# A graph network kernel: the second layer's bases added in halves beside the first graph layer, and each tile turned between the products of the one in front

### Which function is being tuned?

```python
def rgcn_gate_layer(x, row, col, edge_type, basis, att, gate_w, root, bias):
    w = jnp.einsum('rb,bio->rio', att, basis)          # 2 relations, 30 bases of 512 x 512
    x_j = x[col]                                       # 20000 edges
    msgs = []
    for r in range(NUM_RELATIONS):
        gate = jax.nn.sigmoid(x_j @ gate_w[r, :, 0])
        msgs.append(gate[:, None] * x_j @ w[r])
    msg = jnp.where((edge_type == 0)[:, None], msgs[0], msgs[1])
    agg = jax.ops.segment_sum(msg, row, num_segments=x.shape[0])
    return agg + x @ root + bias
...
h = jax.nn.relu(rgcn_gate_layer(x, row, col, edge_type, basis1, att1, gate_w1, root1, bias1))
out = rgcn_gate_layer(h, row, col, edge_type, basis2, att2, gate_w2, root2, bias2)
```

### What was edited?

The sums of the second layer's bases leave the feed-forward layer. There `combine` now adds the first layer's 30 bases alone, with a ring of three buffers. The second layer's 30 bases are loaded by GpSimd's queue in 60 halves of 512 KB, behind its adjacency sums, into a ring of four buffers, and VectorE adds them between its evictions in the first graph layer: three halves ahead of each tile's root eviction, then four ahead of each of the first seven aggregation outputs and two ahead of the eighth. `wrel` is laid out so that the second layer's part lies behind the region of the second layer's adjacency slabs, and both first slabs load ahead.

The input rows of the first layer load by single tiles, and the first two load before the feed-forward layer has ended. In both layers the next tile's transposes stand between the two relation products of the tile in front. The second layer turns `x1` without the copy. The aggregation uses banks 4 and 7, its output in the second layer goes to `xroot`, and the next attention starts before the store of that output. The loops are unrolled.

```diff
-        wrel = qv[:, 0:8192].rearrange("p (l r k) -> p l r k", l=2, r=2)
+        WREL_B = 5100
+        wrel = qv[:, :].rearrange("p (l k) -> p l k", l=2)[:, :, 0:4096].rearrange("p l (r k) -> p l r k", r=2)
...
-        s_basis = [sem(f"basis_ring_{n}") for n in range(4)]
+        s_basis = [sem(f"basis_ring_{n}") for n in range(3)]
+        s_half = sem("half_bases_added")
+        HRING = 4
+        s_hload = [sem(f"half_basis_ring_{n}") for n in range(HRING)]
+        half_ring = [stage[:, 2024 + 1024 * n:3048 + 1024 * n] for n in range(HRING - 1)] + [ctx_flat[:, 0:1024]]
...
-        BLOCKS = 2 * BASES // PAIRS
-        BRING = 4
+        BLOCKS = BASES // PAIRS
+        BRING = 3
...
-                    gl, b = n // (BLOCKS // 2), n % (BLOCKS // 2)
                     sp.wait_ge(s_comb, i * (2 * BLOCKS) + 2 * n + 2)
                     sp.dma_start(wreg[:, n % BRING, :].rearrange("p (k n) -> p k n", k=KC),
-                                 a[f"L0_gnn_basis{gl + 1}"][ds(i * (BLOCKS // 2) + b, 1), :, :].rearrange("o (k p) n -> p (o k) n", p=128)
+                                 a["L0_gnn_basis1"][ds(i * BLOCKS + n, 1), :, :].rearrange("o (k p) n -> p (o k) n", p=128)
                                  ).then_inc(s_basis[n % BRING], 16)
...
             if l == 1:
-                dve.wait_ge(g_sem[1]["z"], 4 + 2 * TILES)
-                dve.wait_ge(g_sem[1]["st"], 16 + 16 * PAIRS)
+                dve.wait_ge(g_sem[1]["z"], 2 * TILES)
...
-                pe.wait_ge(g_sem[1]["out"], OUT_DONE)
+                pe.wait_ge(g_sem[1]["z"], 2 * TILES)
+                pe.wait_ge(g_sem[1]["r"], TILES)
+                pe.wait_ge(g_sem[1]["out"], 2 * TILES - 1)
...
-            with act.Fori(0, PAIRS - 1) as i:
+            pair(0, False)
+            if l == 1:
+                act.wait_ge(g_sem[1]["st"], 16 * PAIRS)
+            with act.Fori(1, PAIRS - 1) as i:
...
             g = g_sem[gl]
             if gl == 0:
                 sp.wait_ge(s_comb, COMB_DONE)
-                sp.wait_ge(m["hf"], 2 + 2 * TILES)
-                sp.wait_ge(s_xnw, 32)
             else:
-                sp.wait_ge(g_sem[0]["r"], 2 + TILES)
+                sp.wait_ge(g_sem[0]["r"], TILES)
             sp.dma_start(root_sb, a[f"L0_gnn_root{gl + 1}"].rearrange("(k p) n -> p k n", p=128)).then_inc(g["w"], 16)
             for r in range(RELS):
                 sp.dma_start(c_gate[:, :, r], a[f"L0_gnn_gate_w{gl + 1}"][r].rearrange("(k p) o -> p (k o)", p=128), allow_slow_non_contiguous=True).then_inc(g["w"], 16)
-            sp.dma_start(b_g, a[f"L0_gnn_bias{gl + 1}"].partition_broadcast(P)).then_inc(g["w"], 16)
             if gl == 0:
-                with sp.Fori(0, PAIRS) as i:
-                    sp.wait_ge(g["xT_pe"], i * 2 + 2)
-                    sp.dma_start(gx, tok(xn_d)[:, ds(i * 2, 2), :]).then_inc(g["x"], 16)
-            def load_slab(i, j):
-                flat = slabs[gl][:, j, :, :].rearrange("p c r -> p (c r)")
+                sp.wait_ge(s_xnw, 32)
+                sp.wait_ge(m["y2_pe"], KC + KC * PAIRS)
+                for t in range(2):
+                    sp.dma_start(gx[:, t, :], tok(xn_d)[:, t, :]).then_inc(s_gx[t], 16)
+                sp.wait_ge(m["hf"], 2 + 2 * TILES)
+            sp.dma_start(b_g, a[f"L0_gnn_bias{gl + 1}"].partition_broadcast(P)).then_inc(g["b"], 16)
+            if gl == 0:
+                for t in range(2, TILES):
+                    sp.wait_ge(g["xT_pe"], t - 1)
+                    sp.dma_start(gx[:, t % 2, :], tok(xn_d)[:, t, :]).then_inc(s_gx[t % 2], 16)
+            def load_slab(t):
+                flat = slabs[gl][:, t % 2, :, :].rearrange("p c r -> p (c r)")
                 for rows in ROWS:
-                    sp.dma_start(flat[rows, :], adj_t[ds(i * 2 + j, 1), rows, :].rearrange("o p n -> p (o n)")).then_inc(s_slab[gl][j], 16)
+                    sp.dma_start(flat[rows, :], adj_t[t, rows, :]).then_inc(s_slab[gl][t % 2], 16)
             if gl == 0:
                 sp.wait_ge(s_sum, 16 * SUMS)
-                load_slab(0, 0)
-                load_slab(0, 1)
...
+            load_slab(0)
+            load_slab(1)
+            if gl == 1:
+                sp.wait_ge(g["r"], TILES)
+                sp.wait_ge(g_sem[0]["agg"], TILES)
+                attn_loads_sp(sp, 1)
+            for t in range(2, TILES):
+                sp.wait_ge(g["agg"], t - 1)
+                load_slab(t)
...
+        def gcn_turn_pe(pe, gl, t):
+            g = g_sem[gl]
+            if gl == 0:
+                pe.wait_ge(s_gx[t % 2], 16 * (t // 2) + 16)
             else:
-                load_slab(0, 0)
-                sp.wait_ge(g["r"], 2 + TILES)
-                sp.wait_ge(g_sem[0]["agg"], 2 + TILES)
-                load_slab(0, 1)
-                attn_loads_sp(sp, 1)
-            sp.sem_inc(g["agg"], 2)
-            with sp.Fori(1, PAIRS) as i:
-                for j in range(2):
-                    sp.wait_ge(g["agg"], i * 2 + j + 1)
-                    load_slab(i, j)
-        def gcn_x_act(act, gl):
-            g = g_sem[gl]
-            with act.Fori(0, PAIRS) as i:
-                act.wait_ge(g["out"], i * 4 + 4)
-                act.dma_start(xin, tok(a["x"])[:, ds(i * 2, 2), :]).then_inc(g["xin"], 16)
-                act.wait_ge(g["out"], i * 4 + 8)
-                act.dma_start(tok(res_d)[:, ds(i * 2, 2), :], gx).then_inc(g["st"], 16)
+                pe.wait_ge(g_sem[0]["out"], 2 * t + 2)
+            if t >= 2:
+                pe.wait_ge(g["gt"], t - 1)
+            for k in range(KC):
+                rows = gx[:, t % 2, 128 * k:128 * k + 128] if gl == 0 else x1[:, t, 128 * k:128 * k + 128]
+                mm = nc.tensor.transpose(psum[t % 2][:, P * k:P * k + P], rows, ident[0:P, 0:P])
+            mm.then_inc(g["xT_pe"], 1)
         def gcn_pe(pe, gl):
             g = g_sem[gl]
-            pe.wait_ge(g["w"], 64)
-            pe.wait_ge(m["hf"], 2 + 2 * TILES)
-            pe.sem_inc(g["z"], 4)
-            pe.sem_inc(g["r"], 2)
-            with pe.Fori(0, PAIRS) as i:
-                pe.wait_ge(g["x"], (i + 1) * (16 if gl == 0 else 1))
-                for j in range(2):
-                    pe.wait_ge(g["gt"], i * 2 + j + 1)
+            pe.wait_ge(g["w"], 48)
+            if gl == 0:
+                pe.wait_ge(s_comb, COMB_DONE)
+                gcn_turn_pe(pe, 0, 0)
+            else:
+                pe.wait_ge(s_half, HALVES_DONE)
+            for t in range(TILES):
+                j = t % 2
+                pe.wait_ge(g["xT"], t + 1)
+                for k in range(KC):
+                    mm = nc.tensor.matmul(psum[j][0:P, 500:502], gx_t[:, j, P * k:P * k + P], c_gate[:, k, :], start=(k == 0), stop=(k == KC - 1))
+                mm.then_inc(g["gt_pe"], 1)
+                if gl == 0 and t == 1:
+                    pe.wait_ge(m["hf"], 2 + 2 * TILES)
+                for r in range(RELS):
+                    if t >= 2:
+                        pe.wait_ge(g["z"], 2 * (t - 2) + r + 1)
                     for k in range(KC):
-                        mm = nc.tensor.transpose(psum[j][:, P * k:P * k + P], gx[:, j, 128 * k:128 * k + 128], ident[0:P, 0:P])
-                    mm.then_inc(g["xT_pe"], 1)
-                for j in range(2):
-                    pe.wait_ge(g["xT"], i * 2 + j + 1)
-                    for k in range(KC):
-                        mm = nc.tensor.matmul(psum[j][0:P, 500:502], gx_t[:, j, P * k:P * k + P], c_gate[:, k, :], start=(k == 0), stop=(k == KC - 1))
-                    mm.then_inc(g["gt_pe"], 1)
-                    for r in range(RELS):
-                        pe.wait_ge(g["z"], i * 4 + 2 * j + r + 1)
-                        for k in range(KC):
-                            mm = nc.tensor.matmul(psum[2 + 3 * j + r][0:P, :], gx_t[:, j, P * k:P * k + P], wrel[:, gl, r, 512 * k:512 * k + 512],
-                                                  start=(k == 0), stop=(k == KC - 1))
-                        mm.then_inc(g["z_pe"], 1)
-                    pe.wait_ge(g["r"], i * 2 + j + 1)
-                    for k in range(KC):
-                        mm = nc.tensor.matmul(psum[4 + 3 * j][0:P, :], gx_t[:, j, P * k:P * k + P], root_sb[:, k, :], start=(k == 0), stop=(k == KC - 1))
+                        mm = nc.tensor.matmul(psum[2 + 3 * j + r][0:P, :], gx_t[:, j, P * k:P * k + P], wrel[:, gl, r, 512 * k:512 * k + 512],
+                                              start=(k == 0), stop=(k == KC - 1))
                     mm.then_inc(g["z_pe"], 1)
-            pe.wait_ge(g["z"], 4 + 2 * TILES)
-            pe.wait_ge(g["gt"], 2 + TILES)
-            pe.sem_inc(g["out"], 4)
-            with pe.Fori(0, PAIRS) as i:
-                for j in range(2):
-                    pe.wait_ge(s_slab[gl][j], i * 32 + 32)
-                    pe.wait_ge(g["out"], i * 4 + 2 * j + 1)
-                    for c in range(COLT):
```

(156 more changed lines are left out.)

2 lines of the change are left out of this document (removed).

### What does the profiler show before the change?

One profiled execution on the slowest core, in us unless ns is written; L12 is line 12 of the kernel. 1 busy time (PEld: TensorE's weight loads), 2 busy tenths in 40 slices (PEclk: granted clock), 3 DMA queues, 4 the chain that ended last, 5 costly groups with the idle time before them and its releaser, 6 DMA issues.

```text
span 3040.5 us, 27921 instructions
## 1 busy us (share of the span) xinstructions
PE 2645.5 (87%) x8756; PEld 1455.5 (48%) x8756; DVE 1529.6 (50%) x3729; ACT 701.9 (23%) x1525; POOL 1021.6 (34%) x833
## 2 busy tenths in 40 slices
PE   3998887999199999999898887898998999998877
PEld 2664555666044444444565545554454444443322
DVE  4556457999400000000225543357666676676664
ACT  1223222211021001100235222133233333322222
POOL 0006686666000000000000000055656665665665
PEclk9998998999699999999999998999999999999999
DMA  8911416777902230243000400088988988998898
GB/s 284 276 41 4 111 1 169 207 206 216 213 29 56 66 83 0 64 116 93 7 0 0 155 0 7 7 280 314 327 308 308 337 317 302 339 328 320 320 346 331
DMA packets 243106, 523.84 MB, mean 172 GB/s; under 512 B 98857, under 2 KB 99232, under 8 KB 238850
## 3 DMA queue, kind: packets, MB, share of 16 engines
q0 software_dynamic: 161392, 348.53, 34.6%
q1 hardware_dynamic: 79072, 169.12, 17.8%
q10 hardware_dynamic: 2550, 5.12, 0.5%
HBM read 489.51 MB, written 45.34 MB: 176 GB/s over the span
## 4 chain that ended last, share of the span: by engine, by line
PE 66%; DVE 14%; issue 7%; DMA 6%; ACT 3%; POOL 1%; SPq 1%; another core or an unknown queue 1%; DVEq 0%; ACTq 0%; POOLq 0%
PE bank L1256 13%; PE bank L1029 10%; PE bank L1014 5%; DVE qv L863 4%; PE bank L1236 4%; PE bank L1246 4%; PE bank L781 3%; PE bank L561 2%; PE bank L1193 2%; PE bank L1019 2%; PE bank L573 2%; PE bank L568 2%; PE bank L592 2%; PE bank L808 2%; PE bank L1205 2%
## 5 line engine op out<-in xcount | busy, mean ns | idle before, releaser
L1156 POOL MEMSET wreg<- 64x2048 f32 x2 | 3.6, 1802 | 1106.9 <-DVE h L711 1106.9
L1256 PE MATMUL bank<-qv,stage 125*125 125x512 f32 x640 | 340.2, 623 | 37.9 <-issue 15.7
L1337 ACT ACTIVATE stage<-ident,qv 125x125 f32<-125x125 f32 x640 | 246.4, 399 | 507.9 <-DVE qv L1490 175.1
L1490 DVE SCALAR_TENSOR_TENSOR qv<-qv 125x512 f32<-125x512 f32 x320 | 237.9, 750 | 152.6 <-DMA qv<-in_L_ffn_rows,qv 69.1
L863 DVE SCALAR_TENSOR_TENSOR qv<-wreg,att_b,qv 128x2048 f32<-128x2048 f32 x120 | 276.8, 2348 | 48.8 <-DMA wreg<-in_L_gnn_basis 42.3
L287 POOL DMA_INDIRECT adj<-e_cnt,e_idx x80 | 176.3, 2204 | 310.0 <-issue 273.6
L1162 POOL DMA_INDIRECT qv<-in_L_ffn_rows,qv x160 | 162.3, 1015 | 221.3 <-DVE qv L1432 113.0
L287 POOL DMA_INDIRECT adj_b<-e_cnt,e_idx x80 | 180.7, 2258 | 71.0 <-DMA adj<-e_cnt,e_idx 39.8
L1256 PEld LDWEIGHTS bank<-qv,stage 125*125 125x125 f32 x640 | 113.6, 193 | 184.0 <-issue 121.1
L1162 POOL DMA_INDIRECT qv<-in_L_ffn_rows,biasb x160 | 163.4, 1021 | 100.8 <-PE bank L1256 74.1
L1256 PE MATMUL bank<-big,stage 125*125 125x512 f32 x320 | 167.0, 617 | 13.3 <-issue 6.4
(11 more groups left out here) (222 smaller groups left out, 4167.6 us busy)
## 6 DMA issues: line engine op xcount, KB each, us to landing
wreg<-in_L_gnn_basis SPq DMA_DIRECT2D x60, 1024.0 KB
big<-in_L_mix_W SPq DMA_DIRECT2D x4, 4096.0 KB
adj<-adj_b POOLq DMA_DIRECT2D x9, 1328.1 KB, 40.9
adj<-wreg SPq DMA_DIRECT2D x5, 2187.5 KB
adj_b<-wreg SPq DMA_DIRECT2D x5, 2187.5 KB
wreg<-adj SPq DMA_DIRECT2D x10, 1093.8 KB
qv<-adj SPq DMA_DIRECT2D x10, 1093.8 KB
big<-cells_t SPq DMA_DIRECT2D x1, 10000.0 KB, 27.0
```

The source lines that it names most:

```text
L1256: nc.tensor.matmul(psum[7][0:P, :], diags[:, s % DRING, :], ring[s % RING][0:P, DIM:ROW], start=(s == 0), stop=(s == SLOTS - 1), skip_grou ...
L1337: nc.scalar.activation(diags[:, s % DRING, :], ident[0:P, 0:P], ACT.Relu, scale=inner[:, s:s + 1]).then_inc(p_diag, 1)
L1490: nc.vector.scalar_tensor_tensor(ring[s % RING][0:P, 0:DIM], ring[s % RING][0:P, 0:DIM], probs_of[t % 2].rearrange("p h k -> p (h k)")[:, ...
```

### What were the times without the change?

| what | value |
|---|---|
| median of 3 runs | 3040.56 us (3040.13 to 3047.05) |
| the profiled execution: its time, its span | 3042.31 us, 3040.5 us |
| PE (TensorE) busy | 2645.5 us, 87% of the span |
| DVE (VectorE) busy | 1529.6 us, 50% |
| from 480 to 870 us: PE, DVE, POOL (GpSimd) busy | 307.20, 309.22, 184.51 us of 390 |
| the same stretch: DMA engines busy, bytes moved | 0.72 of the time, 197 GB/s |
| from 1000 to 1140 us: PE, DVE busy; bytes moved | 137.41, 10.62 us of 140; 81 GB/s |
| from 1450 to 1462 us: PE, DVE, ACT busy | 2.31, 3.46, 1.72 us of 12 |
| L863, base additions, 120 of 128x2048 | 276.8 us, 2348 ns each |
| L1029, aggregation, 800 matmuls in both layers | 345.6 us |
| longest wait of PE from 480 to 1500 us | 72.4 us, at L1004 for the load of `xn_d` into `stage` |

### What did the forecast say?

Where the change acts, TensorE was taken to do nearly all of the time's work, except in one hole. The terms, 72 + 18 + 3 + 6 - 12 = 87 us less, gave 2953 us, range 2928 to 2990.

### Faster or slower?

The kernel now needs 3.2% less time.

The kernel after took 2946.8 us (median of 4 runs, 2939.7 to 2954.3), the kernel before 3043.5 us in the same comparison (3040.1 to 3047.1). The ratio is 0.968, 95% interval 0.965 to 0.971: 97 us less, where the prediction said 87.

What follows compares the result with a forecast made beforehand.

Steps and rivals of the forecast that it cites:

- The hole: Between feed-forward and first graph layer: first layer's sums ready before 770 us, TensorE's wait closed, 72 us less.
- The price of the halves: First graph layer: halves ahead of VectorE's evictions, landing from 800 us, cost TensorE about 12 us at third tile's root product.
- The second layer's products: Second graph layer's products and their lead-in, turned between products: about 119 us against 137, 18 us less.
- The first layer's products: First graph layer's products, turned between products: about 119 us against 122, 3 us less.
- The next attention: In front of the next attention: the 12 us hole loses its store and read wait, about 6 us less.
- The danger that the prediction named: In the graph layers, halves land 7.5 us each, end at 1250 us; kernel about 3128 us; slower: 0.04.

### Why was the prediction right in its time, with two steps wrong?

The main cause, shown: in the kernel before, TensorE stood idle for 72.4 us between the feed-forward layer and the first graph layer, because VectorE was still adding bases of both layers. With the second layer's bases left out of the kernel before, that wait was 22.1 us and the kernel 49 us faster; with them moved beside the first graph layer and the input rows loaded earlier and by tile, it was 14.6 us, and the first graph transposes started 56.3 us earlier. The wait has two parts. Before, the last addition ended 56.9 us behind the feed-forward layer's last matmul, and the last evictions and the rows' load took 15.5 us more; after, it was 6.5 and 8.1 us. So 50.4 of the 57.8 us are the additions and 7.4 the rows. The second cause is the second layer's products, 21.4 us shorter, 15.0 of them by the copy of their input that is gone.

- **The hole, wrong in size.** The prediction said that the first layer's sums would be ready before the feed-forward layer's end and that the 72 us hole would close. It kept 14.6 us. The first layer's last three bases still came 15 us apart, the last added at 778.4 us. The prediction had taken the additions' own time, 138 us over twice the room, and left the sums out for the first layer. They had moved: with half as many bases loading beside them, GpSimd's scatter-adds ended sooner, and the sums were issued at 701.6 us, not 745.4, on the loads of the first layer's last bases. In the kernel before they went out at 696.7 us once the second layer's bases were left out, and at 735.8 and 740.0 us in two other variants of it that kept them. With the sums shortened in the kernel after, the wait was gone. Of the 72.4 us before, 42 were the sums stretching the loads and 30 the additions and the rows behind them: with the sums shortened in the kernel before, 30.4 us stayed. This count overlaps with the 50 us that went with the second layer's bases, as their loads were late by both their number and the sums.
- **The price of the halves, wrong.** The prediction booked 12 us of TensorE for halves that land late, from 800 us on, in front of the evictions. Nothing of it came: TensorE waited for no eviction between 786.6 and 1080 us, and with the halves left out altogether the first layer's products took 121.2 us against 121.3. The step that failed is the wait: the prediction has the third tile's root product wait for the second tile's eviction, behind six halves. In the kernel it waits for the first tile's, behind three, and the fourth tile's root product for the second tile's. The two come 37.1 and 48.7 us behind the first transposes. An estimate from these numbers, with the halves landing at 800 us and the transposes at 770.5 as predicted: three halves and the eviction end near 808 us for a product at 807.6, six near 815 us for one at 819.2, so under 1 us is lost. The landing time was off as well: the sums were 44 us earlier, and the first four halves, issued from 707.5 us on behind them in the queue, took 68.8 to 70.5 us and were there by 780.2 us. VectorE came to them at 791.7 us, after the statistics of the next layer norm, and the first tile's eviction ended 19 us ahead of the third tile's root product. The rest was right: a half took two additions of 1.28 us (1.2 predicted), three or four a tile, and its load 4.4 us in the median.
- These two errors, 14.6 us too little and 12 too much, nearly cancel. That is luck: the first is the sums' work, and the second would have been an error too with the sums where the prediction had them.
- **The second layer's products, right in size.** Predicted 119 us, 18 less; measured 115.6, 21.4 less. But the prediction names only the turn between products as what shortens them, and most of it was the copy: leaving out VectorE's copy of the input in the kernel before brought 15.0 us. Of the other 6.4 us, 3.9 lie in the first two tiles, where the turn in front of the last aggregation tile removed a wait of 1.5 us for the last output and most of the slow first matmuls (8.67 us for sixteen against 6.97). The other eight took 2.5 us less, 0.4 of it because the third tile's transposes now fall ahead of them; the other 2.1 are what the turn between products gave there. Compared with a turn behind each tile's root product it is worth 8.5 us.
- **The first layer's products, 1.0 us less where 3 were predicted.** Their last eight tiles took 92.4 us against 94.9, the same 2.5 us as in the second layer. The first two, with the third tile's transposes now among them, took 28.9 against 27.5. Both kernels have slow matmuls there, behind their waits: the first sixteen relation matmuls took 9.25 us before in place of 6.97, the first eight took 6.42 after in place of 3.54. With the sums shortened in the kernel after, which left no wait, the layer's products took 117.0 us.
- **The next attention, right.** 5.8 us less, 6 predicted: the store of the graph output is no longer in the chain.
- **Not predicted.** The second aggregation lost 4.0 us (175.7 to 171.7). Before, TensorE waited 2.05 us for its second slab, and behind that wait, from 1310.2 to 1325 us, the granted clock was 0.88 of full speed; the matmuls took 173.8 us of busy time in place of 171.8. So half of the 4 us is the wait and half the clock. In three variants of the kernel before the same wait was 1.7 to 2.3 us, and the 320 matmuls behind it took 137.6 us, not 139.3. After, both first slabs load ahead, and no wait for a slab is left.
- **The rest.** These terms make 88.1 us. The medians differ by 97 us. The part of the kernel behind the change took 1571.0 us against 1578.2, but in other kernels with the same code there 1570.5 to 1586.5, so the difference is scatter.

The danger that the prediction named was that the halves land no faster than the bases beside the sums, 7.5 us each. The sums had ended by then: a half load took 4.4 us in the median, and VectorE waited for halves twice, 3.7 us in all. The Trainium skill, "DMA: Bandwidth & Descriptors", section "Issuing engines are not separate DMA queues", says that DMAs issued from any engine run on the same 16 DMA engines and interleave. The traces agree: SyncE's base loads came 15 us apart while GpSimd's sums ran, and 4.7 us apart, at VectorE's pace, with the sums shortened.

The Trainium skill, "VectorE: DVE Perf Modes", section "The TRN2 errata", says that each instruction with its source in SBUF pays a fixed extra latency, and gives (N+151)/0.96 ns for a float32 `tensor_tensor` add. The half addition is another instruction, which multiplies and adds; an estimate by that formula is 1.22 us. The trace has 1.278 us for 1024 elements and 2.346 for 2048, so two halves cost 0.21 us more than one whole, 13 us of VectorE for the 60 pairs, all of it in idle time here. The fixed part, worked out from these two sizes, is 0.21 us in the trace and 0.16 us by the page.

### What carries over to other kernels?

When work leaves a stage, what it competed with there gets faster and starts earlier, and may now collide with what stayed: before you book a stage as empty, ask what is paced by the same DMA engines. A hole in front of a stage is worth splitting by two runs, one without the late work and one without its competitor, as both may be needed to close it. Work put into another stage is free if the engine and the DMA engines have the room there, tile by tile, even with a finer cut that costs more in sum.

### What did the runs show of the hardware that was not expected?

- Loads of 1 MB landed 15 us apart beside the accumulating DMAs, each some 40 us behind its issue, as up to three were under way; the DMA engines then moved 240 GB/s in both kernels. In the gather stage at the end of the kernel after the same engines moved 297 to 372 GB/s.
- GpSimd's indirect scatter-adds ran at the pace that other loads left them. From 590 to 690 us its engine was busy 65.8 us and 207 GB/s were moved before, 79.4 us and 106 GB/s after, and the 160 of them ended some 43 us earlier.
- In the kernel before, TensorE's granted clock was 0.50 of full speed from 785 to 820 us, in the middle of its wait of 72.4 us: the lower of the two clock levels, 1.2 against 2.4 GHz. The Trainium skill, "Advanced Engine Details and Errata", section "Clock Domains", says that the array's clock is gated to 1.2 GHz when idle, and the trace agrees for this wait.
- Short stretches went both ways. In front of each of the second to fifth pairs of the second layer's tiles, the kernel before has 2.9 us in which TensorE did nothing but its transposes. The sixteen matmuls behind took 6.97, 9.96, 6.97 and 8.45 us. The four at the start of the 9.96 us took 3.75 us, 0.94 each against 0.44 at full speed, with 0.50 as the granted clock from 1196.6 to 1200.5 us; behind the second pair's stretch, from 1166 to 1182 us, it was 1.00.
